# Layer-1 recurrence: the products of GpSimd issued by VectorE between its steps

## The diff under test

Every operation that GpSimd did for the pairs and the outputs is issued by VectorE instead, with the same operands, buffers and semaphores. In each block of 16 steps VectorE issues after step 2 the output products of the block before, after step 4 the first group of pair products of the next block, after step 6 their sum, after step 8 the second group, after step 10 the sum of the output products and after step 12 the added term. For the first block the pair products stand ahead of all steps, for the last block the output work stands behind them. GpSimd keeps the norms and the shifted differences of each chunk.

```diff
@@ -966,24 +966,24 @@
             t0 = (blk % NB) * HB
             return seq_v[:, (blk // NB) % 2, :, t0 + 1 - first:t0 + HB:2]
 
-        def pool_pairs_a(pool, blk):
+        def dve_pairs_a(dve, blk):
 
             buf = blk % 2
             two = [P, 2, DH, PB]
-            pool.wait_ge(r.seq, per(blk // NB, 192, 192))
+            dve.wait_ge(r.seq, per(blk // NB, 192, 192))
             if blk >= 2:
 
-                pool.wait_ge(r.step, (blk - 1) * PB)
+                dve.wait_ge(r.step, (blk - 1) * PB)
             kb = seq_of(blk, KB, 1)
-            pool.tensor_tensor(dot_prod[:, buf, 0:2, :, :], kb, seq_of(blk, PLACE[A_], 0).unsqueeze(1).to_broadcast(two), ALU.mult)
-            pool.tensor_tensor(dot_prod[:, buf, 2:4, :, :], kb, seq_of(blk, PLACE[R_], 1).unsqueeze(1).to_broadcast(two),
+            dve.tensor_tensor(dot_prod[:, buf, 0:2, :, :], kb, seq_of(blk, PLACE[A_], 0).unsqueeze(1).to_broadcast(two), ALU.mult)
+            dve.tensor_tensor(dot_prod[:, buf, 2:4, :, :], kb, seq_of(blk, PLACE[R_], 1).unsqueeze(1).to_broadcast(two),
                                ALU.mult).then_inc(r.dprod, 1)
-            pool.tensor_tensor(kb_w[:, buf, :, :, :], kb, seq_of(blk, PLACE[W_], 0).unsqueeze(1).to_broadcast(two), ALU.mult)
-
-            pool.tensor_copy(by_state[:, buf, 0, :, :], seq_of(blk, PLACE[A_], 1))
-            pool.tensor_tensor(by_state[:, buf, 1:3, :, :], seq_of(blk, slice(PLACE[A_], PLACE[W_] + 1), 0),
+            dve.tensor_tensor(kb_w[:, buf, :, :, :], kb, seq_of(blk, PLACE[W_], 0).unsqueeze(1).to_broadcast(two), ALU.mult)
+
+            dve.tensor_copy(by_state[:, buf, 0, :, :], seq_of(blk, PLACE[A_], 1))
+            dve.tensor_tensor(by_state[:, buf, 1:3, :, :], seq_of(blk, slice(PLACE[A_], PLACE[W_] + 1), 0),
                                seq_of(blk, PLACE[W_], 1).unsqueeze(1).to_broadcast(two), ALU.mult)
-            pool.tensor_copy(rows_kb[:, buf, 2, :, :], seq_of(blk, PLACE[B_], 0)).then_inc(r.wr, 1)
+            dve.tensor_copy(rows_kb[:, buf, 2, :, :], seq_of(blk, PLACE[B_], 0)).then_inc(r.wr, 1)
 
         def dve_dots(dve, blk):
 
@@ -994,25 +994,25 @@
             dve.tensor_reduce(dots[:, blk % 2, :, :], dot_prod[:, blk % 2, :, :, :].rearrange("p x k t -> p x t k"), AX.X,
                               ALU.add).then_inc(r.dots, 1)
 
-        def pool_pairs_b(pool, blk):
+        def dve_pairs_b(dve, blk):
 
             buf = blk % 2
             two = [P, 2, DH, PB]
-            pool.wait_ge(r.dots, blk + 1)
-            pool.wait_ge(r.wr, blk + 1)
-            pool.tensor_tensor(kb_dot[:, buf, :, :, :], dots[:, buf, 0:2, :].unsqueeze(2).to_broadcast(two),
+            dve.wait_ge(r.dots, blk + 1)
+            dve.wait_ge(r.wr, blk + 1)
+            dve.tensor_tensor(kb_dot[:, buf, :, :, :], dots[:, buf, 0:2, :].unsqueeze(2).to_broadcast(two),
                                rows_kb[:, buf, 2, :, :].unsqueeze(1).to_broadcast(two), ALU.mult).then_inc(r.kbd, 1)
-            pool.wait_ge(r.kbd, blk + 1)
-            pool.tensor_tensor(rows_kb[:, buf, 0:2, :, :], kb_dot[:, buf, :, :, :], kb_w[:, buf, :, :, :], ALU.add).then_inc(r.rows, 1)
+            dve.wait_ge(r.kbd, blk + 1)
+            dve.tensor_tensor(rows_kb[:, buf, 0:2, :, :], kb_dot[:, buf, :, :, :], kb_w[:, buf, :, :, :], ALU.add).then_inc(r.rows, 1)
             wide = [P, PB, I, DH]
-            pool.tensor_tensor(vk[:, 1, :, :, :], v_of(blk, 0).rearrange("p i t -> p t i").unsqueeze(3).to_broadcast(wide),
+            dve.tensor_tensor(vk[:, 1, :, :, :], v_of(blk, 0).rearrange("p i t -> p t i").unsqueeze(3).to_broadcast(wide),
                                seq_of(blk, PLACE[K_], 0).rearrange("p k t -> p t k").unsqueeze(2).to_broadcast(wide), ALU.mult)
-            pool.wait_ge(r.rows, blk + 1)
-            pool.tensor_tensor(vk[:, 0, :, :, :], v_of(blk, 1).rearrange("p i t -> p t i").unsqueeze(3).to_broadcast(wide),
+            dve.wait_ge(r.rows, blk + 1)
+            dve.tensor_tensor(vk[:, 0, :, :, :], v_of(blk, 1).rearrange("p i t -> p t i").unsqueeze(3).to_broadcast(wide),
                                rows_kb[:, buf, 0, :, :].rearrange("p k t -> p t k").unsqueeze(2).to_broadcast(wide),
                                ALU.mult).then_inc(r.vkp, 1)
-            pool.wait_ge(r.vkp, blk + 1)
-            pool.tensor_tensor(terms[:, buf, :, 5, :, :], vk[:, 0, :, :, :], vk[:, 1, :, :, :], ALU.add).then_inc(r.vk, 1)
+            dve.wait_ge(r.vkp, blk + 1)
+            dve.tensor_tensor(terms[:, buf, :, 5, :, :], vk[:, 0, :, :, :], vk[:, 1, :, :, :], ALU.add).then_inc(r.vk, 1)
 
         def dve_steps(dve, c, t0, t1):
 
@@ -1039,35 +1039,45 @@
                 dve.wait_ge(r.outer, n + 1)
                 dve.tensor_reduce(hist[:, buf, s, :, :], terms[:, buf, s, 2:6, :, :].rearrange("p x i k -> p i k x"), AX.X,
                                   ALU.add).then_inc(r.step, 1)
-                if s == 8 and blk + 1 < NT * NB:
-                    dve_dots(dve, blk + 1)
-                if s == 12 and blk:
-                    dve_outputs(dve, blk - 1)
-
-        def pool_products(pool, blk):
+                if s == 2 and blk:
+                    dve_products(dve, blk - 1)
+                if blk + 1 < NT * NB:
+                    if s == 4:
+                        dve_pairs_a(dve, blk + 1)
+                    if s == 6:
+                        dve_dots(dve, blk + 1)
+                    if s == 8:
+                        dve_pairs_b(dve, blk + 1)
+                if blk:
+                    if s == 10:
+                        dve_summed(dve, blk - 1)
+                    if s == 12:
+                        dve_outputs(dve, blk - 1)
+
+        def dve_products(dve, blk):
 
             buf = blk % 2
-            pool.tensor_tensor(first_r[:, buf, :, :], seq_of(blk, PLACE[W_], 1), seq_of(blk, PLACE[R_], 1), ALU.mult).then_inc(r.omore, 1)
-            pool.wait_ge(r.step, (blk + 1) * PB)
+            dve.tensor_tensor(first_r[:, buf, :, :], seq_of(blk, PLACE[W_], 1), seq_of(blk, PLACE[R_], 1), ALU.mult).then_inc(r.omore, 1)
+            dve.wait_ge(r.step, (blk + 1) * PB)
             if blk >= 2:
-                pool.wait_ge(r.osum, blk - 1)
+                dve.wait_ge(r.osum, blk - 1)
             wide = [P, PB, I, DH]
-            pool.tensor_tensor(o_prod[:, buf, :, 1, :, :], hist[:, buf, :, :, :],
+            dve.tensor_tensor(o_prod[:, buf, :, 1, :, :], hist[:, buf, :, :, :],
                                seq_of(blk, PLACE[R_], 0).rearrange("p k t -> p t k").unsqueeze(2).to_broadcast(wide), ALU.mult)
             by = first_r[:, buf, :, :].rearrange("p k t -> p t k").unsqueeze(2).to_broadcast(wide)
             before = hist[:, 1 - buf, PB - 1:PB, :, :] if blk else state0[:, :, :].unsqueeze(1)
-            pool.wait_ge(r.omore, 3 * blk + 1)
-            pool.tensor_tensor(o_prod[:, buf, 0:1, 0, :, :], before, by[:, 0:1], ALU.mult)
-            pool.tensor_tensor(o_prod[:, buf, 1:PB, 0, :, :], hist[:, buf, 0:PB - 1, :, :], by[:, 1:PB], ALU.mult).then_inc(r.oprod, 1)
+            dve.wait_ge(r.omore, 3 * blk + 1)
+            dve.tensor_tensor(o_prod[:, buf, 0:1, 0, :, :], before, by[:, 0:1], ALU.mult)
+            dve.tensor_tensor(o_prod[:, buf, 1:PB, 0, :, :], hist[:, buf, 0:PB - 1, :, :], by[:, 1:PB], ALU.mult).then_inc(r.oprod, 1)
             small = [P, I, PB]
-            pool.tensor_tensor(o_more[:, buf, 0, :, :], sums[:, buf, :, 0, :].rearrange("p t i -> p i t"),
+            dve.tensor_tensor(o_more[:, buf, 0, :, :], sums[:, buf, :, 0, :].rearrange("p t i -> p i t"),
                                dots[:, buf, 3, :].unsqueeze(1).to_broadcast(small), ALU.mult)
-            pool.tensor_tensor(o_more[:, buf, 1, :, :], v_of(blk, 1), dots[:, buf, 2, :].unsqueeze(1).to_broadcast(small),
+            dve.tensor_tensor(o_more[:, buf, 1, :, :], v_of(blk, 1), dots[:, buf, 2, :].unsqueeze(1).to_broadcast(small),
                                ALU.mult).then_inc(r.omore, 1)
-            pool.wait_ge(r.omore, 3 * blk + 2)
-            pool.tensor_tensor(o_more[:, buf, 2, :, :], o_more[:, buf, 0, :, :], o_more[:, buf, 1, :, :], ALU.add).then_inc(r.omore, 1)
-
-        def dve_outputs(dve, blk):
+            dve.wait_ge(r.omore, 3 * blk + 2)
+            dve.tensor_tensor(o_more[:, buf, 2, :, :], o_more[:, buf, 0, :, :], o_more[:, buf, 1, :, :], ALU.add).then_inc(r.omore, 1)
+
+        def dve_summed(dve, blk):
 
             c, t0 = blk // NB, (blk % NB) * HB
             dve.wait_ge(r.oprod, blk + 1)
@@ -1077,13 +1087,13 @@
             dve.tensor_reduce(o_seq[:, c % 2, :, t0:t0 + HB].rearrange("p i (s x) -> p s x i", x=2), o_prod[:, blk % 2, :, :, :, :],
                               AX.X, ALU.add).then_inc(r.osum, 1)
 
-        def pool_outputs(pool, blk):
+        def dve_outputs(dve, blk):
 
             c, t0 = blk // NB, (blk % NB) * HB
             o1 = o_seq[:, c % 2, :, t0:t0 + HB:2]
-            pool.wait_ge(r.osum, blk + 1)
-            pool.wait_ge(r.omore, 3 * blk + 3)
```

(31 more changed lines are left out.)

## The program it belongs to

```python
xx = prev - x                      # prev: x shifted by one token
proj = lambda mix, W: einsum('btd,ed->bte', x + xx * mix, W)
r, v = heads(proj(x_r, W_r)), heads(proj(x_v, W_v))
w = -softplus(heads(proj(x_w, W_w)));  k = tanh(heads(proj(x_k, W_k)))
a, b = _l2norm(heads(proj(x_a, W_a))), _l2norm(heads(proj(x_b, W_b)))
g = sigmoid(proj(x_g, W_g))
def step(S, ins):                  # S: batch, head, 8 x 8
    r_t, w_t, k_t, v_t, a_t, b_t = ins
    Sa = einsum('bhvk,bhk->bhv', S, a_t)
    S = S * exp(w_t)[:, :, None, :] + Sa[..., None] * b_t[:, :, None, :] + v_t[..., None] * k_t[:, :, None, :]
    return S, einsum('bhvk,bhk->bhv', S, r_t)
_, o = lax.scan(step, 0, ...)      # 512 tokens, one after the other
# then: group norm of o over each head, times g, times W_o, plus b_o
```

## Where the time went without the edit

| | |
|---|---|
| median of 3 runs | 1922.98 us (1917.44 to 1931.04) |
| the profiled execution | 1917.93 us, span 1916.1 us |
| busy over the span | PE 65%, PEld 34%, DVE 58%, ACT 30%, POOL 22% |
| busy in 1000 to 1100 us | DVE 92.69 us, POOL 46.69 us, PE 0.56 us, ACT 3.11 us |
| busy in 1100 to 1200 us | DVE 92.61 us, POOL 45.83 us, PE 22.02 us, ACT 9.89 us |
| chain that ended last, 880 to 1420 us | DVE L1037 19.9%, L1032 18.1%, L1040 14.7%, L1035 9.7%, issue 6.8% |
| operations of a step alone | L1032 321 ns, L1037 266 ns (medians) |

### Its profile

One profiled execution on the slowest core, in us unless ns is written; L12 is line 12 of the kernel. 1 busy time (PEld: TensorE's weight loads), 2 busy tenths in 40 slices (PEclk: granted clock), 3 DMA queues, 4 the chain that ended last, 5 costly groups with the idle time before them and its releaser, 6 DMA issues.

```text
span 1916.1 us, 21880 instructions
## 1 busy us (share of the span) xinstructions
PE 1242.0 (65%) x7620; PEld 644.2 (34%) x7620; DVE 1116.9 (58%) x3052; ACT 573.6 (30%) x1079; POOL 425.1 (22%) x565
## 2 busy tenths in 40 slices
PE   5999999999999799998120021031010466667887
PEld 2444444344433377776010000010000244453332
DVE  5666665665463122222289999999996344434553
ACT  0455655555455333332110010010000033332222
POOL 2232220000000000000144544534543022211222
PEclk7899999999899799999665565565555577665555
DMA  2000000000000200000403013031100221100000
GB/s 83 13 14 14 15 15 1 14 2 13 2 1 1 99 1 1 1 1 1 93 22 71 0 44 60 0 78 26 40 9 11 43 55 25 22 8 0 1 1 22
DMA packets 58849, 44.38 MB, mean 23 GB/s; under 512 B 8418, under 2 KB 54914, under 8 KB 58002
## 3 DMA queue, kind: packets, MB, share of 16 engines
q1 hardware_dynamic: 58490, 42.58, 9.5%
q10 hardware_dynamic: 248, 0.40, 0.1%
HBM read 28.14 MB, written 10.20 MB: 20 GB/s over the span
## 4 chain that ended last, share of the span: by engine, by line
DVE 29%; PE 23%; issue 5%; DMA 4%; POOL 3%; ACT 1%; SPq 1%; POOLq 0%; DVEq 0%; ACTq 0%
DVE terms L1037 6%; PE st_bank L756 6%; DVE terms L1032 6%; DVE hist L1040 5%; DVE sums L1035 3%; PE smax_bank L746 3%; PE st_bank L746 3%; PE st_bank L1479 3%; DMA q_stack<-scr_q 2%; POOL t L1393 1%; PE st_bank L1450 1%; DVE o_seq L1077 1%; PE smax_bank L1467 1%; DVE inv L895 1%; PE smax_bank L1442 1%
## 5 line engine op out<-in xcount | busy, mean ns | idle before, releaser
L458 PE MATMUL st_bank<-q_t,k_t 32*128 32x512 f32 (+4 forms) x1152 | 352.3, 571 | 7.0 <-ACT probs L626 5.8
L626 ACT ACTIVATE probs<-st_bank 128x512 f32<-128x512 f32 (+3 forms) x576 | 273.4, 526 | 223.4 <-PE st_bank L458 220.1
L438 PE MATMUL smax_bank<-k_t,q_t 32*128 32x512 f32 (+3 forms) x490 | 181.5, 577 | 6.3 <-DMA k_t<-qk_f 5.6
L458 PEld LDWEIGHTS st_bank<-q_t,k_t 32*128 32x128 f32 (+1 forms) x1152 | 120.7, 181 | 180.9 <-ACT probs L626 121.7
L708 PE MATMUL mix_bank<-ident,xn 128*128 128x128 f32 x32 | 9.4, 448 | 215.8 <-DVE xn L534 215.8
L651 POOL TENSOR_SCALAR sdev<-meanvar 128x4 f32<-128x4 f32 x24 | 5.5, 229 | 638.5 <-DVE meanvar L528 638.5
L438 PE MATMUL mix_bank<-k_t,q_t 32*128 32x512 f32 (+3 forms) x270 | 140.9, 603 | 0.0
L478 PE MATMUL pv_bank<-probs,v_aug 128*32 128x512 f32 (+4 forms) x1152 | 135.2, 541 | 2.6 <-ACT heads_T L638 1.8
L438 PE MATMUL st_bank<-k_t,q_t 32*128 32x512 f32 (+3 forms) x264 | 135.7, 595 | 0.1
L819 DVE SCALAR_TENSOR_TENSOR x_sb<-st_bank,gates,x_sb 128x128 f32<-128x128 f32 x128 | 36.0, 345 | 160.0 <-PE st_bank L756 160.0
L756 PEld LDWEIGHTS st_bank<-down,hidden 128*128 128x128 f32 x1024 | 119.9, 194 | 10.5 <-issue 10.5
(11 more groups left out here) (334 smaller groups left out, 2658.0 us busy)
## 6 DMA issues: line engine op xcount, KB each, us to landing
seqs<-scr_seq SPq DMA_DIRECT2D x40, 256.0 KB, 6.7
scr_seq<-dense SPq DMA_DIRECT2D x24, 256.0 KB, 2.3
q_stack<-scr_q SPq DMA_DIRECT2D x24, 128.0 KB
rope<-in_rope SPq DMA_DIRECT2D x2, 1024.0 KB, 5.8
q_t<-qk_f SPq DMA_DIRECT2D x32, 64.0 KB, 2.1
up<-in_up SPq DMA_DIRECT2D x1, 2048.0 KB, 8.3
down<-in_down SPq DMA_DIRECT2D x1, 2048.0 KB, 12.8
scr_q<-parts SPq DMA_DIRECT2D x4, 384.0 KB, 2.5
```

The lines of the kernel that those rows point to most:

```text
L438: m = pe.matmul(to[:, 0:w], q_t[at, g, qt * P:(qt + 1) * P], k_t[at, g, 0:w], start=True, stop=True)
L458: pe.matmul(score_banks[u % 3][0:kn, 0:T - q0], k_t[at, g, k0:k0 + kn], q_t[at, g, q0:T], start=True, stop=True).then_inc(a.st, 1)
L626: act.activation(probs[0:kn, q % NPR, k, 0:T - q0], score_banks[u % 3][0:kn, 0:T - q0], ACT.Exp).then_inc(a.ex, 1)
```

## Timing with the edit

New time over old: 1.0122, so slower.

The changed kernel takes 1945.83 us (median of 4 runs, 1941.18 to 1951.86), the kernel before 1921.22 us over its 4 runs then (1917.44 to 1931.04). The ratio is 1.0122, 95% interval 1.0069 to 1.0175: slower by 24.6 us, with 13 to 34 us in the interval.

A forecast was written before the change was run, and what follows sets the result against it. VectorE, busy 92% of layer 1's recurrence, was taken as the bound: 131 us of added work less 86 us saved gives +45 us on 1923, so 1968 us, between 1940 and 1992 us in 8 cases of 10.

The forecast's parts named there:

- the terms of +131 and -86 us: In layer 1's recurrence: 131 us of moved operations added on VectorE, 86 us saved by stretch, mixes, ends and hand-overs going away.
- What bounded the kernel: Layer 1's recurrence, about 960 to 1400 us, is bound by VectorE, busy 92%; nothing moved onto it is hidden.
- The hidden cost: A step's third and first operations, stretched to about the end of GpSimd's beside them, give back 48 and 28 us.
- The added operations: GpSimd's 19 operations a block cost VectorE 9.2 us, less about 1.0 of overlap: 8.2 us times 16 blocks, 131 us.
- the start and end of the recurrence: GpSimd's head and tail of the recurrence and hand-overs go away, about 8 us saved.
- the mixes: Mixes of x plus its shifted difference times a factor, on VectorE: about 2 us saved.
- The strides: Four wide products of a block read one operand at 64 bytes or wider: about 3.9 us; the dense fifth 0.69.
- the way to a time not slower: Wide products at dense rate (107 us), hand-overs and starts giving some 15 us more: 1929 us; within 1% had chance 0.08.
- The worry that a stride of 8 bytes costs the same as the wide ones: The moved 256-element products, taken at about 0.43 us each, may cost as the wider strides do: +14 us.

## Looking back

### Why the prediction was right, and where its sizes were off

**The main cause.** The change is slower because the 19 operations a block that left GpSimd cost 110 us on VectorE, the engine that set the pace of the recurrence, while their leaving gave back only 77 us of waiting inside the steps and 4 us at the ends. Two traces show it: from the first step to the last one 511.3 us before and 543.4 us after, made of -77.3 us inside the steps and +109.5 us between them. The ends give -4.1 us, which leaves +28 us; the medians say +24.6 us (1921.22 to 1945.83 us), with 13 to 34 us in the interval. The forecast was 1968 us, +45 us. The time came out 22 us under it, inside the range of 1940 to 1992 us but only 6 us above its lower end; the terms of +131 and -86 us were off by 10 and 7 us, both in the same direction.

**What bounded the kernel: right.** The forecast took VectorE to be the limit, busy 92% of the recurrence, so that nothing put on it is hidden. From the first step to the last it was busy 472.7 of 511.3 us before, 92%, and 506.3 of 543.5 us after, 93%. But 77 us of the busy time before were waiting for GpSimd, which the profile counts into an operation's duration.

**The hidden cost: right.** The forecast said that a two-input operation of VectorE waits for the end of a GpSimd operation in flight, and priced this at 76 us in the steps. Measured were 77.3 us. The step's third operation fell from 453 to 266 ns in the mean, the first from 430 to 317 ns. Three runs show the mechanism. With GpSimd's operations left out or cut to one step's share in the kernel before, from the third block on, the steps took 441.2 instead of 511.3 us. With products that nobody uses added on GpSimd to the changed kernel, they took 620.6 instead of 543.4 us. With memsets of about the same length in their place, 546.4 us. The Trainium skill has this rule on the page "SBUF — State Buffer", section "Who interferes with whom": a VectorE instruction with two SBUF inputs contends with a GpSimd instruction that reads SBUF, and not with one that only writes it. The trace agrees: 1.36 us beside a product, 0.27 us beside a memset.

**The added operations: right in busy time, too dear in elapsed time.** The forecast took 9.2 us of durations a block, less 1.0 us of overlap, times 16 blocks, 131 us. The durations came to 147.9 us in all, 9.2 a block. But a block's groups delay the steps by 7.6 us, not 8.2: independent operations start some 0.1 us before the one ahead has ended, and each group also fills the gap between two steps. This is the largest mis-sized term, some 10 us in 16 blocks. The forecast counted 16 blocks, so the 7.6 us of one block belong to the start and end of the recurrence; counted so, these gave 11.7 us (4.1 + 7.6) where the forecast had 8, and the mixes 3.8 us where it had 2. With 1 us more of stretch these make the difference between the +45 us forecast and the +28 us of the traces.

**The strides: right.** The forecast charged 1.0 us for wide products with an operand read at 64 bytes or more, by the reduction that takes 1.00 us for 512 elements so read; they took 0.97 to 1.03 us, and one of them 1.19 us in the mean, because it met the shifted difference of GpSimd in some blocks (1.87 us at most). So the way to a time not slower, wide products at the dense rate, did not open. Its sum was also too low: four products of 0.69 instead of some 1.0 us make 7.1 us a block and not 6.7, which is 113 us in 16 blocks and 1935 us, not 1929. The worry that a stride of 8 bytes costs the same as the wide ones didn't come true: 0.42 us for 256 elements. The Trainium skill, page "SBUF — State Buffer", section "Door 1: The DMA port swizzle (why `[64,N]` ≈ `[32,N]`)", says that SBUF is read in lines of 16 bytes and wants two hits a line for full speed. The trace agrees for these two strides.

**By group.** Moving the pair products alone brings the whole loss. With the outputs back on GpSimd the steps took 543.5 us, as with all moved, and the kernel 1949.80 us against 1919.54 us for the kernel before: what the outputs save on VectorE, 34.5 us, they take back as stretch. Moving the output products alone gave steps of 525.0 us in one trace, 13.7 over the kernel before, and 1948.63 us against 1930.66 us. The two groups' losses don't add up, 32.2 and 13.7 us alone and 32.1 together, mainly because a group left on GpSimd then meets operations of VectorE that it didn't meet before: an operation of the norm was stretched by 10.5 us beside the pair products, and the moved pair products by some 5 us beside the output products. That moving fewer operations than all is better than moving all is shown by that one trace and not by the times.

### What to carry to other kernels

Two engines that share an access to SBUF aren't free helpers to each other: price what a helper's reading takes from the busy engine by comparing the same instruction beside it and alone, here 77 us for the 222 us of GpSimd work that left the steps. These 77 us stand in the profile as VectorE's busy time, so a busy share of 92% doesn't say that the engine has 92% of work. Then weigh it against what the work would cost on the busy engine itself, here 110 us, by the delay it causes between dependent operations and not by the sum of durations. A GpSimd operation that only writes costs VectorE's two-input products next to nothing, though it can hold up a copy of VectorE (1.47 us instead of 0.22), and a GpSimd operation with two inputs costs those products up to about its own length.

### What was not expected

A small operation placed behind a dependent one is almost free: the added term, 0.22 us long, delays the next step by 0.02 us, because the next step would have waited 0.40 us from the start of the last operation anyhow.

VectorE's one-input `xn` of the norm is shut out too: with the pair products on GpSimd beside it and the order changed, its median went from 0.34 to 1.45 us in the recurrence, while sums (0.22 and 0.37 us) never moved. The same section of the Trainium skill's page "SBUF — State Buffer" says that a scalar operation of VectorE can enter a mode that uses both ports, where its operands allow it, and then contends, and a sum on this chip never does. The trace agrees with both.

The whole program's time scatters by up to 25 us between runs of one kernel (1913.38 to 1938.13 us), enough to hide a term of 18 us. A part of it arises ahead of the recurrence, in code that is the same in all these kernels. The windows view of 600 to 900 us (busy time and instructions of PE, its weight loads, VectorE, ScalarE and GpSimd, then granted clock, transfer share and GB/s) has for the kernel before

```profile
600.00:900.00 300.00, 283.83 (x1584) 193.31 (x1581) 67.92 (x309) 110.12 (x184) 5.08 (x8) 0.95 0.04 17
```

and for the run with GpSimd's work nearly taken away

```profile
600.00:900.00 300.00, 284.29 (x1487) 185.26 (x1483) 66.79 (x302) 107.70 (x180) 5.07 (x8) 0.89 0.05 17
```

The granted clock was 0.89 instead of 0.95 and the first step began at 975.1 instead of 959.9 us. TensorE was busy 284 of the 300 us in both. So the length of the changed stretch in the trace is the better measure of a change this small.
